# A gated cross-attention and expert layer: first weights split earlier, last batches reordered, identity matmuls, second product by row halves

## The edit

The first expert's weights are split in pieces in steps 3 to 7 of the attention, ahead of each step's residual, and no longer after the plan; steps 5 and 6 take one half of the input weights' low part each, step 7 both halves of the output weights' low part. In the last step the second half of the values comes before the transposition of the batch before on TensorE, and ScalarE keeps the values in that same step. The gates and ranks of the last two batches go to memory banks of their own. TensorE multiplies the identity with itself 18 times before the first transposition, 7 times after all scatters have landed and 3 times behind the first transposition of slots. In the second product the high half of the hidden layer comes first, then its low half for rows 0 to 127 and then for rows 128 to 255; each half of the rows is signalled, weighted and scattered by itself, and the bias times the weight is made ahead of it.

```diff
--- before
+++ after
@@ -39,6 +39,9 @@
...
     GH = 4
+    AT_START = 18
+    IN_GAP = 7
+    BEHIND = 3
     NG = H // GH
@@ -160,7 +164,14 @@
...
         RB = bank[:, 7, :]
-        GT = AT[:, 0:ST * E].rearrange("p (s e) -> p s e", s=ST)
+        LATE = B - 2
+
+        def gate_bank(b):
+            flat = AT if b < LATE else bank[:, 2 * (b - LATE), :]
+            return flat[:, 0:ST * E].rearrange("p (s e) -> p s e", s=ST)
+
+        def rank_bank(b):
+            return AT if b < LATE else bank[:, 2 * (b - LATE) + 1, :]
         HB = [bank[:, i, :] for i in range(HP)]
@@ -381,10 +392,10 @@
...
             def results(t):
-                after = value(pool, t + 1)
-                pool.wait_ge(plan_done, 1)
-                pool.wait_ge(y_sb_done, after)
                 for s in range(SS):
+                    after = value(pool, t * SS + (s + 2))
+                    pool.wait_ge(plan_done, 1)
+                    pool.wait_ge(y_sb_done, after)
                     pool.indirect_dma_start(
@@ -463,7 +474,7 @@
...
                     queries(b + 1)
-                if 0 <= b - 1 < B:
+                if 0 <= b - 1 < B - 1:
                     keep_values(b - 1)
@@ -473,6 +484,8 @@
...
                     weigh(b, 1)
+                if b == B - 1:
+                    keep_values(b)
                 if 0 <= b - 1 < B:
@@ -641,17 +656,25 @@
...
-            def split_first():
-
-                dve.wait_ge(w_in_in[0], 16)
-                dve.tensor_copy(w_in_sb[0][:, 0, :, :], w_in_raw[0][:, :, :]).then_inc(w_in_high, 1)
-                dve.wait_ge(w_out_in[0], 16)
-                dve.tensor_copy(w_out_sb[0][:, 0, :, :], w_out_raw[0][:, :, :]).then_inc(w_out_high, 1)
-                dve.wait_ge(w_in_high, 1)
-                dve.tensor_tensor(w_in_sb[0][:, 1, :, :], w_in_raw[0][:, :, :], w_in_sb[0][:, 0, :, :], ALU.subtract)
-                dve.wait_ge(w_out_high, 1)
-                dve.tensor_tensor(w_out_sb[0][:, 1, :, :], w_out_raw[0][:, :, :], w_out_sb[0][:, 0, :, :], ALU.subtract
-                                  ).then_inc(w_split, 1)
+            def first_weights(b):
+
+                if b == 3:
+                    dve.wait_ge(w_in_in[0], 16)
+                    dve.tensor_copy(w_in_sb[0][:, 0, :, :], w_in_raw[0][:, :, :]).then_inc(w_in_high, 1)
+                if b == 4:
+                    dve.wait_ge(w_out_in[0], 16)
+                    dve.tensor_copy(w_out_sb[0][:, 0, :, :], w_out_raw[0][:, :, :]).then_inc(w_out_high, 1)
+                    dve.wait_ge(w_in_high, 1)
+                if b in (5, 6):
+                    c = b - 5
+                    dve.tensor_tensor(w_in_sb[0][:, 1, c, :], w_in_raw[0][:, c, :], w_in_sb[0][:, 0, c, :], ALU.subtract)
+                if b == 7:
+                    dve.wait_ge(w_out_high, 1)
+                    for c in range(2):
+                        half = slice(c * HP, (c + 1) * HP)
+                        ins = dve.tensor_tensor(w_out_sb[0][:, 1, half, :], w_out_raw[0][:, half, :],
+                                                w_out_sb[0][:, 0, half, :], ALU.subtract)
+                    ins.then_inc(w_split, 1)
@@ -714,6 +737,7 @@
...
                     norm1(b + 2)
+                first_weights(b)
                 if 0 <= b - 1 < B:
@@ -751,7 +775,6 @@
...
             dve.tensor_copy(plan[0:1, 3 * E:4 * E], n_tiles[0:1, :]).then_inc(plan_done, 1)
-            split_first()
@@ -807,17 +830,18 @@
...
                     keep_tail(t + 1)
-                    dve.wait_ge(y_done, t + 1)
+                    dve.wait_ge(meta_step, 5 * t + 5)
+                    for s in range(SS):
+                        ins = dve.tensor_scalar(b_wgt[:, s, :], b_out_sb[:, bass.ds(e, 1), :].squeeze(1),
+                                                wgt[:, s:s + 1], None, ALU.mult)
+                    ins.then_inc(b_wgt_done, 1)
                     dve.wait_ge(y_sent, t * (16 * SS) + 16)
+                    dve.tensor_copy(dest_i[:, :], dest_f[:, :])
+                    dve.wait_ge(b_wgt_done, t + 1)
                     for s in range(SS):
-                        ins = dve.tensor_tensor(y_sb[:, s, :], YB[s][:, 0:D], b_out_sb[:, bass.ds(e, 1), :].squeeze(1),
-                                                ALU.add)
-                    ins.then_inc(yb_read, 1)
-                    dve.tensor_copy(dest_i[:, :], dest_f[:, :])
-                    dve.wait_ge(yb_read, t + 2)
-                    for s in range(SS):
-                        ins = dve.tensor_scalar(y_sb[:, s, :], y_sb[:, s, :], wgt[:, s:s + 1], None, ALU.mult)
-                    ins.then_inc(y_sb_done, 1)
+                        dve.wait_ge(y_done, t * SS + (s + 1))
+                        dve.scalar_tensor_tensor(y_sb[:, s, :], YB[s][:, 0:D], wgt[:, s:s + 1], b_wgt[:, s, :],
+                                                 ALU.mult, ALU.add).then_inc(y_sb_done, 1)
@@ -924,22 +948,28 @@
...
                 pe.wait_ge(xn2_t_done, b + 1)
-                pe.wait_ge(x2_done, min(b + 1, B))
-                if b >= 1:
-                    pe.wait_ge(rank_read, b)
+                if b == LATE:
+                    pe.wait_ge(tanh_done, B * NG)
+                if b < LATE:
+                    pe.wait_ge(x2_done, b + 1)
+                    if b >= 1:
+                        pe.wait_ge(rank_read, b)
+                gt = gate_bank(b)
                 for s in range(ST):
                     for c in range(DC):
-                        ins = pe.matmul(GT[:, s, :], xn2_t[:, c, s * P:(s + 1) * P], wg_sb[:, c, :],
+                        ins = pe.matmul(gt[:, s, :], xn2_t[:, c, s * P:(s + 1) * P], wg_sb[:, c, :],
                                         start=(c == 0), stop=(c == DC - 1))
...
                 pe.wait_ge(member_done, b + 1)
-                pe.wait_ge(x2_done, min(b + 2, B))
+                if b < LATE:
+                    pe.wait_ge(x2_done, b + 2)
+                rk = rank_bank(b)
                 flat = member[:, :, :].rearrange("p s e -> p (s e)")
-                pe.matmul(AT[:, 0:ST * E], tri[:, :], flat, start=True, stop=True)
-                pe.matmul(AT[:, ST * E:2 * ST * E], all_ones[:, :], flat, start=True, stop=True).then_inc(rank_done, 1)
+                pe.matmul(rk[:, 0:ST * E], tri[:, :], flat, start=True, stop=True)
+                pe.matmul(rk[:, ST * E:2 * ST * E], all_ones[:, :], flat, start=True, stop=True).then_inc(rank_done, 1)
@@ -962,12 +992,20 @@
...
                     scores(b + 1, 1)
+                if b == B - 1:
+                    values(b, 1)
                 if 0 <= b - 1 < B:
                     turn_xn2(b - 1)
-                if b < B:
+                if b < B - 1:
                     values(b, 1)
+            def keep_busy(n):
+
+                for _ in range(n):
+                    pe.matmul(AT[:, 0:P], ident[:, :], ident[:, :], start=True, stop=True)
+
             pe.wait_ge(ident_done, 1)
+            keep_busy(AT_START)
             turn_queries(0)
@@ -1001,23 +1039,28 @@
...
                     turn_slots(t + 1)
-                    pe.wait_ge(yb_read, t + 1)
-                    for h_part, w_parts in ((0, (0, 1)), (1, (0,))):
+                    pe.wait_ge(y_sb_done, t * SS + 1)
+                    for m in range(FC):
+                        if m % 2 == 0:
+                            pe.wait_ge(gelu_high, t * HP + (m // 2 + 1))
+                        for s in range(SS):
+                            for w_part in range(2):
+                                pe.matmul(YB[s][:, 0:D], hid_parts[:, 0, m, s * P:(s + 1) * P],
+                                          w_out_sb[i][:, w_part, m, :], start=(m == 0 and w_part == 0), stop=False)
+                    for s in range(SS):
                         for m in range(FC):
-                            if m % 2 == 0 and h_part == 0:
-                                pe.wait_ge(gelu_high, t * HP + (m // 2 + 1))
-                            elif m % 2 == 0:
+                            if m % 2 == 0 and s == 0:
                                 pe.wait_ge(hid_low, t * HP + (m // 2 + 1))
-                            for s in range(SS):
-                                for w_part in w_parts:
-                                    ins = pe.matmul(YB[s][:, 0:D], hid_parts[:, h_part, m, s * P:(s + 1) * P],
-                                                    w_out_sb[i][:, w_part, m, :],
-                                                    start=(m == 0 and h_part == 0 and w_part == 0),
-                                                    stop=(m == FC - 1 and h_part == 1))
-                    ins.then_inc(y_done, 1)
+                            ins = pe.matmul(YB[s][:, 0:D], hid_parts[:, 1, m, s * P:(s + 1) * P],
+                                            w_out_sb[i][:, 0, m, :], start=False, stop=(m == FC - 1))
+                        ins.then_inc(y_done, 1)
             pe.wait_ge(rank_read, B)
+            for i in range(2):
```

(18 more changed lines are left out.)

## The computation

```python
# x (8, 256, 256); ctx (8, 120, 256); 16 heads; 8 experts, 2 of them per token
def xattn(query, key, value, mask, W_out, scale, log_C):
    u = einsum('hbqd,hbkd->hbqk', q, k) * scale / sqrt(d_k)
    logits = where(mask, -inf, tanh(u) * exp(log_C))
    attn = softmax(logits, axis=-1)
    out = heads_joined(einsum('hbqk,hbkd->hbqd', attn, v))
    return out @ W_out.T

def ffn(x, W_gate, W_in, b_in, W_out, b_out):
    top_w, top_idx = top_k(x @ W_gate, 2)
    combine = one_hot(top_idx) weighted by softmax(top_w)
    for e in range(8):
        h = gelu(x @ W_in[e] + b_in[e])                  # 256 -> 1024
        out = out + combine[..., e, None] * (h @ W_out[e] + b_out[e])
    return out

x = x + tanh(g_xattn) * xattn(layernorm(x), ctx, ctx, mask, W_out, scale, log_C)
x = x + tanh(g_ffn) * ffn(layernorm(x), W_gate, W_in, b_in, W_out, b_out)
```

## Where the time went without the edit

| what | us |
| --- | --- |
| time, median of 3 runs (lowest, highest) | 393.19 (392.96, 393.81) |
| the profiled execution's own time | 393.26 |
| its span in the profile | 391.5 |
| TensorE busy in the span | 333.0 |
| VectorE, ScalarE, GpSimd busy | 264.9, 196.0, 133.3 |
| TensorE's wait for its first input | 8.7 |
| TensorE's wait for the first slots | 19.0 |
| TensorE busy in 128 to 146 us | 0.0 |
| TensorE busy in 200 to 300 us | 98.34 |
| VectorE's wait for the projection in a late step | 1.52 |
| projection (line 914, 8 matmuls) of the batch before the last, of the last | 1.93, 3.50 |
| first product (line 997, 48 matmuls), first tile, a later tile | 7.54, 5.61 |

### Profiler output for the unedited kernel

The page is one execution under the profiler, slowest core; times in us unless marked ns, Lnnn a source line. Parts: engine busy times, 40 slices in busy tenths (PEclk is TensorE's granted clock), DMA queues, the critical chain, the costliest instruction groups (busy, mean ns, idle before and its releaser), DMA issues.

```text
span 391.5 us, 9495 instructions
## 1 busy us (share of the span) xinstructions
PE 333.0 (85%) x3328; PEld 308.3 (79%) x3329; DVE 264.9 (68%) x711; ACT 196.0 (50%) x391; POOL 133.3 (34%) x169
## 2 busy tenths in 40 slices
PE   1799999999974008999999999999999999999970
PEld 0677777767752008999999999999999999999970
DVE  3736777766444905778876987869788868875550
ACT  1777788767910104346653456534566434664430
POOL 2512356643455820024332134320343212333113
PEclk9999999999986556999999999999999999999996
DMA  6996255227211125332765729456236622332222
GB/s 188 304 296 188 89 187 163 83 51 275 71 68 68 54 68 170 129 53 30 207 133 115 215 30 273 71 130 198 27 54 191 145 41 31 77 54 42 39 27 27
DMA packets 35028, 45.63 MB, mean 117 GB/s; under 512 B 3135, under 2 KB 30783, under 8 KB 34879
## 3 DMA queue, kind: packets, MB, share of 16 engines
q1 hardware_dynamic: 24184, 30.30, 26.2%
q0 software_dynamic: 7088, 9.51, 13.5%
q10 hardware_dynamic: 3735, 5.55, 4.6%
HBM read 29.49 MB, written 15.86 MB: 116 GB/s over the span
## 4 chain that ended last, share of the span: by engine, by line
PE 81%; DVE 6%; issue 4%; POOL 3%; DMA 3%; ACT 1%; POOLq 0%; SPq 0%; DVEq 0%
PE bank L997 28%; PE bank L1013 28%; PE bank L841 5%; PE bank L914 4%; PE bank L866 4%; PE bank L884 4%; PE bank L893 3%; PE bank L904 2%; PE bank L932 2%; POOL slot_rows L328 2%; DVE pay L584 1%; DMA x_all<-x 1%; DVE bn L522 1%; DMA xs<-slot_rows 1%; DMA slot_rows<-pay,slot_i 1%
## 5 line engine op out<-in xcount | busy, mean ns | idle before, releaser
L506 ACT ACTIVATE hid_parts<-bank,b_in_now 128x256 fp32r<-128x256 f32 x152 | 66.7, 512 | 131.1 <-PE bank L997 131.1
L388 POOL DMA_INDIRECT out<-y_sb,dest_i x38 | 66.3, 1745 | 178.7 <-DVE y_sb L819 172.9
L997 PE MATMUL bank<-xs_t,w_in_sb 128*128 128x256 f32 x912 | 113.3, 284 | 4.2 <-issue 2.7
L997 PEld LDWEIGHTS bank<-xs_t,w_in_sb 128*128 128x128 f32 x912 | 110.6, 191 | 5.9 <-issue 4.0
L1013 PE MATMUL bank<-w_out_sb,hid_parts 128*128 128x256 f32 x912 | 112.5, 282 | 0.0
L1013 PEld LDWEIGHTS bank<-w_out_sb,hid_parts 128*128 128x128 f32 x912 | 109.2, 189 | 0.0
L506 ACT ACTIVATE hid<-bank,b_in_now 128x256 f32<-128x256 f32 x152 | 67.5, 526 | 0.0
L791 DVE TENSOR_TENSOR hid_parts<-hid,hid_parts 128x512 fp32r<-128x512 f32 x76 | 51.8, 683 | 6.2 <-ACT hid L506 6.2
L328 POOL DMA_INDIRECT slot_rows<-pay,slot_i x32 | 38.4, 1201 | 10.2 <-issue 7.3
L433 ACT ACTIVATE probs<-bank,scal 120x1024 f32<-120x1024 f32 x32 | 34.6, 1125 | 4.5 <-PE bank L866 3.7
L443 ACT ACTIVATE probs<-probs,key_bias,scal 120x2048 f32<-120x2048 f32 x16 | 33.7, 2107 | 0.3
(11 more groups left out here) (115 smaller groups left out, 332.8 us busy)
## 6 DMA issues: line engine op xcount, KB each, us to landing
w_in_raw<-w_in SPq DMA_DIRECT2D x6, 1024.0 KB, 5.9
w_out_raw<-w_out SPq DMA_DIRECT2D x6, 1024.0 KB, 9.3
xs<-slot_rows SPq DMA_DIRECT2D x20, 260.0 KB
slot_rows<-pad SPq DMA_DIRECT2D x16, 260.0 KB, 4.4
out<-x_all SPq DMA_DIRECT2D x8, 256.0 KB, 2.1
w_in_raw<-w_in ACTq DMA_DIRECT2D x2, 1024.0 KB, 5.9
w_out_raw<-w_out ACTq DMA_DIRECT2D x2, 1024.0 KB, 8.3
keys_raw<-keys_dram SPq DMA_DIRECT2D x8, 240.0 KB, 11.1
```

The costliest lines, as they stand in the source:

```text
L388: pool.indirect_dma_start(out=out, out_offset=bass.IndirectOffsetOnAxis(ap=dest_i[:, s:s + 1], axis=0), in_=y_sb[:, s, :], in_offset=None, ...
L506: ins = act.activation(out[:, m + k, :], HB[m // 2][:, k * SLOT:(k + 1) * SLOT], ACT.Gelu, bias=b_in_now[i][:, m + k:m + k + 1])
L997: ins = pe.matmul(HB[m // 2][:, (m % 2) * SLOT:(m % 2 + 1) * SLOT], w_in_sb[i][:, w_part, c, m * P:(m + 1) * P], xs_t[:, x_part, c, :], st ...
```

## A guess before measuring

TensorE, busy 98 to 99% in 19 expert tiles, was taken as hardly touched; gains lie in the stretch before and the end: 393.2 - 6.1 - 1.1 - 1.3 - 1.8 + 0.8 = 383.7 us, 8 in 10 between 380 and 387.5.

## On the chip

Faster: a run takes 2.9% less time than it did.

The changed kernel takes 382.03 us (median of 4 runs, 380.24 to 384.89) where the kernel before takes 393.5 us in the same rounds (392.96 to 393.86): a ratio of 0.9712, 95% interval 0.9673 to 0.975, or 11.5 us less. Executions of the changed kernel lie up to 4.7 us apart, and the profiled one was its fastest (380.24 us), so the two traces show 13.0 us of span between them (391.5 against 378.5), some more than the medians do.

What follows compares the result with a forecast made beforehand.

Steps and rivals of the forecast that it cites:

- The scatters: Last four scatters on GpSimd: with the split gone from beside them, two are no longer stretched, saving 6.1 us.
- The cost of the split's pieces in the attention steps: Attention steps: pieces of 1.2 us on VectorE cost perhaps 0.3 us in three steps, 0.8 us in all.
- The earlier reciprocal of the last batch: End of attention: last batch's second half of values starts earlier, but VectorE holds the reciprocal until its normalisation; 1.1 us saved.
- the limit that the prediction named: Last batch: VectorE holds the reciprocal until its normalisation is through, which the split's 2.3 us piece moves to about 110.
- With less idle time ahead of it the last projection may keep the full clock: Last projection 1.93 us against 3.50; with a warmed first product, 1.3 us counted of a possible 3.5.
- The matmuls at the start change little: Start of the kernel: the added matmuls fit into 8.7 us of waiting and change little; no term in the sum.
- The end by halves: Behind the last tile: by halves the first scatter starts about 1.9 us earlier and the second follows; 1.8 us counted.
- The way to the other side: Second product: late low halves stop TensorE 0.6 us in each of 19 tiles, losing 11.4 us, about 395 us; slower 0.04.

## Review

### Why the prediction was right in its sum, and where its terms missed

The prediction was 383.7 us, between 380 and 387.5; the kernel takes 382.03. The main cause of the 11.5 us is that VectorE's split of the first weights no longer runs beside GpSimd's last four scatters, which gives 6.0 of the 13.0 us between the two traces: with the split alone put back behind the plan the changed kernel takes 387.66 us, and with the split alone held back until the scatters have landed the kernel before falls from 393.5 to 388.83.

- **The scatters, forecast 6.1 us: right.** While VectorE splits, two of the four scatters take 3.21 and 4.83 us instead of 0.96; without it the time from the first scatter's start to the last one's goes from 9.92 to 3.90 us, 6.02 less. In the kernel before, 6.43 us of those two scatters lie beside VectorE's split, and they are 6.12 us longer than they are alone: they all but stand still. The Trainium skill, "SBUF — State Buffer", section "Who interferes with whom", says that a cast on VectorE can enter a mode in which it contends with GpSimd for a shared pair of ports, and that a VectorE instruction with two inputs in SBUF contends with a GpSimd instruction that reads SBUF. The trace agrees for both: the first stretched scatter lies beside the casts, the second beside the subtractions. The same section says that whichever starts first keeps the pair for its whole instruction. The second scatter agrees with that, for it began while a subtraction ran; the first differs, for it had run 0.75 us when the cast began and was held up all the same, while the cast took 1.21 us, about as long as alone (1.23); and elsewhere a scatter and a subtraction that begins 0.02 us after it run side by side with neither slowed (0.97 and 0.66 us). In the attention steps no piece of the split lies beside a scatter (the closest begins 1.4 us after one has ended), so the hold-up did not move with them.
- **The cost of the split's pieces in the attention steps, forecast 0.8 us: about right.** From the third transposition of queries to the sixth batch's rows the changed kernel loses 0.56 us; the steps between batches take 12.59 to 12.89 us instead of 12.58 to 12.65.
- **The earlier reciprocal of the last batch, forecast 1.1 us: right, by the limit that the prediction named.** It starts 2.31 us earlier, of which 1.18 had been won before; it follows straight on the normalisation in VectorE's order.
- **"With less idle time ahead of it the last projection may keep the full clock", and with the first product 1.3 us of a possible 3.5: too small, and the step is not tied to the projection.** The last batch's projection took 1.98 us instead of 3.50, and the stretch up to the first scatter won 3.26 us in all, 2.1 beyond the reciprocal; the first product won 1.2 more. So the two were worth 3.3 us. With the old order put back, the projection still took 1.96 us, but the sums and values ahead of it ran at half the clock (1.94 us instead of 1.08 for the sums), and the stretch was as long as ever. In all three traces with the old order TensorE first waits 1.9 to 2.5 us, and after that the clock falls from 1.00 to 0.50, at once or up to 6 us later, and one dense group of matmuls or another runs slowly. In the four traces with the new order that wait is at most 0.7 us (0.65 in the changed kernel), and the clock stays at 1.00 through the last projection; in the changed kernel it fell only at about 119 us, ahead of little but a gate. That is a sequence in seven traces; no run shows that the wait itself brings the fall.
- **"The matmuls at the start change little": wrong.** The waiting was seen, but not that the work behind it ran at half rate: the first 24 matmuls of scores took 2.22 us and take 1.31 behind the identity products. The third transposition of queries starts 1.74 us earlier in the pair of traces, and 1.4 us on the mean of four traces with identity products and three without.
- **The end by halves, forecast 1.8 us: right.** From the last matmul to the last wait's end it is 6.0 us instead of 7.9; with the old end put back, 8.0.
- **The way to the other side**, TensorE stopping in each tile for low halves that come too late: it did not happen. Idle time ahead of the new group of matmuls is 0.0 us, and the tiles take 223.0 us against 222.6. By the order of the matmuls only the last low halves of a tile are needed 0.7 us sooner, and the first no sooner, not "every low half".

In the pair of traces the gain is 3.5 us larger than the forecast 9.5: 1.7 at the start, 2.0 by the clock later, 0.2 in the attention, less 0.4 lost in the tiles. The median lies only 1.7 us under the forecast, since the traces show the fastest of four executions (380.24 us). The two terms that were sized too small, or put at nothing, miss by 3.7 us on the same side, so that the range held owes something to its width. How much of the identity products' gain every execution gets stays open: the median without the identity products is only 1.07 us higher, within the intervals.

### What to carry to other kernels

Look at whether an engine's scatters are longer than their siblings, and at what another engine runs beside exactly those: work off the critical path can hold up work on it, and moving it by a few microseconds, even to a later time, can win most of what taking it out of the stretch wins (here 4.7 us against 5.6). Count a wait of TensorE ahead of a dense group also by what the next matmuls cost where they then run at half rate, not by its length alone: the last batch's projection took 3.50 us at the lower clock and 1.98 at the full one. Where parts of a result leave by a chain of steps, signalling them in halves pays once, behind the last tile, and nothing inside tiles whose length TensorE sets.

### What the runs showed of the hardware that was not expected

A scatter of 128 rows takes 0.96 us on GpSimd alone; beside VectorE's split of the first weights two of them came to a near stop, one of which had begun first, and VectorE was not slowed there (1.21 us beside the scatter, 1.23 without it, for the same cast). Not every overlap costs that, and not always is it GpSimd that waits. Three scatters and what VectorE runs beside them, two from the kernel before and one from the changed kernel; the scatters of the results (L388, L399) take 1.55 us alone, and these casts 0.69:

```profile
62.60 0.97 POOL L328 DMA_INDIRECT slot_rows<-pay,slot_i  x1 [0.30 <-issue]
62.62 0.66 DVE L549 TENSOR_TENSOR keys<-keys_raw,keys 128x480 fp32r<-128x480 f32 x1
...
179.24 2.50 POOL L388 DMA_INDIRECT out<-y_sb,dest_i  x1 [0.31 <-issue]
179.00 1.22 DVE L670 TENSOR_TENSOR w_in_sb<-w_in_raw,w_in_sb  x1
180.74 0.90 DVE L675 CAST w_out_sb<-w_out_raw  x1
...
164.30 1.98 POOL L399 DMA_INDIRECT out<-y_sb,dest_i  x1 [7.68 <-DVE y_sb L843]
165.50 0.69 DVE L688 CAST w_in_sb<-w_in_raw  x1 [0.17 <-issue]
```

Where a subtraction begins 0.02 us after the scatter, neither is slowed; one that was running when the scatter began costs it 0.95 us, about the time that the subtraction still ran. A cast that begins 1.20 us after the scatter holds it up to 0.09 us behind the cast's own end; yet the cast of 0.90 us was itself held up by 0.21, beside a scatter. So beside the last four scatters the split stood where it cost most: its subtractions ran as the second scatter began, and its casts as the first was about to end. Why it goes by these moments no run here shows.

The granted clock reads 1.00 in the first 20 us of the kernel before, although its matmuls there run at about half rate: four transpositions take 1.09 us, later 0.66 at the same reading. So a reading of 1.00 ahead of the first matmuls is to be checked by the durations. In the changed kernel the clock fell to 0.50 between 13 and 20 us, after the identity products and a wait of 2 us, and the second group of scores took 2.64 us, against 2.28 in the kernel before: what was won at the start was in part given back. Where the clock changes is not fixed to an instruction: with the same instructions up to 23 us, the third transposition started at 22.65 to 24.19 us in four kernels. The Trainium skill, "TensorE: Matmul & The Clock Gate", section "What's actually happening", says that the number of slow matmuls at the start of one kernel differs from run to run; these four traces, each of another kernel but alike in that part, agree: the same second group of scores takes 2.64, 2.23, 2.39 and 1.97 us in them.
